# Label rows in chunks of five instead of ten, in twice as many buffers of half the size

## What was changed

A chunk has five label rows (750 KB) instead of ten (1500 KB), so there are 160 chunks instead of 80; each descriptor row is 6000 bytes instead of 12000. Each buffer becomes two halves: 16 buffers instead of 8 during the main stage, 23 instead of 11 after it (five in W7's ring where two were, two in the first factors' room where one was). The distances between chunks in the main stage are 5 and 8 matmuls in turn where they were 13, and 10 where they were 20. Of the chunks after the main stage GpSimd takes two, two, two and one row in turn, where it took four and three.

```diff
-LK = 10
+LK = 5
 LC = K // LK
 CHUNKS = BT * LC
-SBUFS, TBUFS = 8, 11
-MORE = 56
+SBUFS, TBUFS = 16, 23
+MORE = 112
...
-    return 0 if c in LABEL_X else 3 + (1 - c % 2)
+    return 0 if c in LABEL_X else (2, 2, 2, 1)[c % 4]
...
-PREFETCH += [(SUMMED[GROUPS - 1] + 2 + 4 * n, GROUPS - 1) for n in range(SBUFS - 5)] + [(H_AT[BT - 1] + 6, GROUPS - 1)]
+PREFETCH += [(SUMMED[GROUPS - 1] + 2 + 4 * n, GROUPS - 1) for n in range(3)] + [(H_AT[BT - 1] + 6, GROUPS - 1)]
+
+PREFETCH = [(x + 2 * n, j) for x, j in PREFETCH for n in range(2)]
...
-        x = later(x, 13 if c < 2 * LC else 20) if c % LC else max(later(DONE[t], 18), later(x, 14))
+        step = (10 if t == 2 else 8 if c % 2 else 5) if c % LC else 0
+        x = later(x, step) if c % LC else max(later(DONE[t], 18), later(x, 8))
...
-        spare = sb("spare", [P, LK * E])
+        spare = sb("spare", [P, 2 * LK * E])
...
-            n = label_slot(c)[0]
-            n, size = HOMES[n] if n < SBUFS else n, LK * E
-            if n < 6:
-
-                return sflat[:, n * LK * EW:n * LK * EW + size]
-            if n == 6:
-                return early[:, 0:size]
-            if n == 7:
-                return spare[:, :]
-            if n < 10:
-                return rflat[:, (n - 8) * size:(n - 7) * size]
-            return flat1[:, 0:size]
+            n, size = label_slot(c)[0], LK * E
+            if n < SBUFS:
+                home, half = HOMES[n // 2], n % 2 * size
+                if home < 6:
+
+                    return sflat[:, home * 2 * LK * EW + half:home * 2 * LK * EW + half + size]
+                return (early if home == 6 else spare)[:, half:half + size]
+            if n < SBUFS + RAWS:
+                return rflat[:, (n - SBUFS) * size:(n - SBUFS + 1) * size]
+            n -= SBUFS + RAWS
+            return flat1[:, n * size:(n + 1) * size]
...
-                    if sent == SBUFS - 1:
+                    if HOMES[sent // 2] == 6:
                         sp.wait_ge(s_hx, BT)
-                    if HOMES[sent] == SBUFS - 1:
+                    if HOMES[sent // 2] == 7:
```

More of the change, by code:

```diff
@@ L649, in _ @@
                     sp.wait_ge(s_cf, len(TILES))
-                if label_slot(c) == (TBUFS - 1, 1):
+                if label_slot(c) == (SBUFS + RAWS, 1):
                     sp.wait_ge(s_cr, len(TILES))
```

## What the kernel has to compute

```python
e = jnp.stack([tbl_0[ids[:, 0]], ..., tbl_49[ids[:, 49]]], axis=1)       # 512 x 50 x 300
q1 = _attn_pool(x, mask, w1, b1, w2)
q2 = _attn_pool(x, mask, w3, b3, w4)
h = jnp.concatenate([q1, q2], axis=1) @ w5 + b5
f6 = h @ w6 + b6
cross = h[:, iu] * h[:, ju] * g
f7 = cross @ w7 + b7
out8 = jnp.concatenate([f6, f7], axis=1) @ w8 + b8
z = jnp.einsum('bu,bku->bk', out8, label_embedding)                       # labels 512 x 200 x 300, 123 MB
h = jnp.concatenate([z, dense_ctx], axis=1)
h = jnp.maximum(h @ W_top1 + b_top1, 0.0)
h = jnp.maximum(h @ W_top2 + b_top2, 0.0)
y = h @ W_top3
```

## The kernel as it stood

| | |
|---|---|
| time, median of 3 runs (range) | 1068.83 us (1066.85 to 1071.88) |
| profiled execution: its time, its span | 1067.0 us, 1065.0 us |
| TensorE matmul busy | 884.4 us (83%) |
| VectorE busy | 780.1 us (73%) |
| ScalarE busy | 593.0 us (56%) |
| GpSimd busy | 319.0 us (30%) |
| DMA | 331.32 MB, mean 311 GB/s, 91534 packets |

### Profiler output for the unedited kernel

One profiled execution on the slowest core, in us unless ns is written; L12 is line 12 of the kernel. 1 busy time (PEld: TensorE's weight loads), 2 busy tenths in 40 slices (PEclk: granted clock), 3 DMA queues, 4 the chain that ended last, 5 costly groups with the idle time before them and its releaser, 6 DMA issues.

```text
span 1065.0 us, 13152 instructions
## 1 busy us (share of the span) xinstructions
PE 884.4 (83%) x3514; PEld 648.8 (61%) x3514; DVE 780.1 (73%) x2824; ACT 593.0 (56%) x1629; POOL 319.0 (30%) x352
## 2 busy tenths in 40 slices
PE   0575989998999999999979998999999888984212
PEld 0254656776667677677757776777777666662212
DVE  4871997849969889698668871877785646669773
ACT  2643596958666555653224543635434677766543
POOL 7777757453415300001000002000002002225874
PEclk9788999999999999999989999899999999997555
DMA  8645988899756757578999999888989999997993
GB/s 250 239 119 147 353 313 292 282 318 317 243 188 235 217 190 231 219 284 286 350 416 414 416 403 336 304 346 343 365 344 345 411 410 412 409 389 326 423 426 133
DMA packets 91534, 331.32 MB, mean 311 GB/s; under 512 B 12258, under 2 KB 49324, under 8 KB 81220
## 3 DMA queue, kind: packets, MB, share of 16 engines
q1 hardware_dynamic: 78404, 296.86, 74.3%
q0 software_dynamic: 12288, 33.29, 10.6%
q10 hardware_dynamic: 768, 0.34, 0.1%
HBM read 329.45 MB, written 0.95 MB: 310 GB/s over the span
## 4 chain that ended last, share of the span: by engine, by line
PE 49%; DMA 19%; DVE 18%; issue 5%; ACT 4%; POOL 4%; SPq 0%; ACTq 0%; POOLq 0%; DVEq 0%
PE acc L1191 40%; DMA raw<-in_w 10%; DVE early L789 6%; DMA stream<-in_lab 6%; DVE room L741 5%; PE xp L1140 4%; POOL stream L672 4%; DVE cross L819 3%; ACT raw L968 2%; DVE stream L878 2%; ACT xp L912 2%; DMA second<-h_rows 2%; PE xp L1170 1%; PE xp L1250 1%; PE acc L1210 1%
## 5 line engine op out<-in xcount | busy, mean ns | idle before, releaser
L1191 PE MATMUL acc<-raw,cross 128*128 128x300 f32 (+1 forms) x2840 | 745.8, 423 | 51.9 <-ACT raw L968 23.4
L1191 PEld LDWEIGHTS acc<-raw,cross 128*128 128x128 f32 (+1 forms) x2840 | 541.7, 193 | 245.9 <-DVE cross L822 30.9
L968 ACT ACTIVATE raw<-raw,g 128x300 f32<-128x300 f32 (+1 forms) x910 | 410.7, 532 | 252.7 <-DMA raw<-in_w 248.0
L819 DVE TENSOR_TENSOR cross<-first,second 128x640 f32<-128x640 f32 (+1 forms) x276 | 223.1, 827 | 151.6 <-DMA second<-h_rows 110.8
L672 POOL DMA_INDIRECT stream<-in_pair,idx x200 | 200.7, 1003 | 144.8 <-DVE early L789 65.8
L878 DVE CUSTOM_DVE_ANT_0 stream<-stream,xp 128x300 f32<-128x300 f32 x496 | 195.9, 463 | 8.7 <-DMA stream<-in_lab 8.3
L741 DVE SCALAR_TENSOR_TENSOR room<-stream,wsc 128x300 f32<-128x300 f32 x400 | 168.1, 472 | 13.8 <-DMA stream<-in_pair,idx 13.8
L695 POOL DMA_DIRECT2D room<-h_rows x30 | 20.6, 1003 | 439.1 <-DVE cross L831 315.9
L912 ACT ACTIVATE xp<-stream 128x300 f32<-128x300 f32 x200 | 84.2, 421 | 41.4 <-DMA stream<-in_pair,idx 36.4
L707 POOL TENSOR_TENSOR stream<-stream,o 128x300 f32<-128x300 f32 x64 | 55.1, 891 | 122.6 <-DMA stream<-in_lab 117.8
L789 DVE SCALAR_TENSOR_TENSOR early<-stream,room,early 128x301 f32<-128x301 f32 x192 | 91.4, 533 | 0.0
(11 more groups left out here) (91 smaller groups left out, 334.4 us busy)
## 6 DMA issues: line engine op xcount, KB each, us to landing
raw<-in_w SPq DMA_DIRECT2D x190, 750.0 KB, 7.3
stream<-in_lab SPq DMA_DIRECT2D x56, 1500.0 KB, 12.6
spare<-in_lab SPq DMA_DIRECT2D x9, 1500.0 KB, 12.4
early<-in_lab SPq DMA_DIRECT2D x9, 1500.0 KB, 13.8
second<-h_rows SPq DMA_DIRECT2D x46, 256.0 KB
raw<-in_lab SPq DMA_DIRECT2D x4, 1500.0 KB, 27.3
second<-h_rows SPq DMA_DIRECT2D x46, 128.0 KB
stream<-in_pair,idx POOLq DMA_INDIRECT x200, 4.5
```

What stands on the lines that cost most here:

```text
L819: ins = dve.tensor_tensor(cross[:, x % CR, 0:n, :], first[:, t, DG * s:DG * s + n, :], other.unsqueeze(1).broadcast_to([P, n, P]), ALU.mult)
L968: act.activation(tile, tile, ACT.Copy, scale=g[0:rows_of(u, k), DG * u + k:DG * u + k + 1])\
L1191: ins = pe.matmul(acc[:, t, 0:E], cross[0:rows, x % CR, k, :], raw[0:rows, v % RAWS, k * E:(k + 1) * E], start=False, stop=x == DONE[t] an ...
```

## Forecast, written ahead of the run

The prediction took the end to be bound by label bytes over DMA rate plus the last chunk's work. Gains of 2 + 2 + 1.5 less 1.5 us made some 4 us faster: 1064.5 us, range 1055 to 1073.

## Timing with the edit

New time over old: 1.0043, so close to no change.

The changed kernel takes 1073.24 us (median of 20 runs, 1069.58 to 1077.52) where the kernel before took 1068.31 us in the same comparison (median of 20, 1065.43 to 1071.88). The ratio is 1.0043, with a 95% interval of 1.003 to 1.0055: about 4.6 us slower. The profiled execution has a span of 1069.7 us.

The account below looks back on a forecast made before the run.

Parts of the forecast that it names:

- What bounds the end: After the last tile: the end is set by label bytes over DMA rate, plus the work on the last chunk.
- The last chunk: At the end: GpSimd left one row instead of three, ScalarE one sum instead of three; about 2 us gained.
- The pause after the last tile: From 960 to 990 us: buffers free after five rows and half a chunk more room give back about 2 us.
- Distances and shares stay as they were.: Whole change: moves no bytes; per ten rows, distances and the shares of VectorE and GpSimd stay as they were.
- W7 and second factors sooner: From 700 to 880 us: smaller bursts let W7 and second factors land sooner; 1.5 us gained, bounded by TensorE's 7.5 idle us.
- The packets: DMA queues: 10240 more packets, at most 17.6 ns each, 11.3 us over 16 engines; much hides behind TensorE, 1.5 us lost.
- The way to be slower: Where DMA is full: packet cost falls wholly there, 11.3 us less 5.5 gained, about 1075 us; chance of slower 0.15.

## Looking back

### Why the prediction was wrong

The changed kernel took 1073.24 us where 1064.5 were forecast and the kernel before took 1068.31. The main cause of the loss is the halved distance between the chunks, through one thing that it does at the end of the main stage: it leaves 1.5 MB of label loads in SyncE's queue behind the last W7 load where there were 3 MB. The DMA engines, which are full before and after, run dry and stand until ScalarE's first sums after the last product free a label buffer. In both traces they run dry at 960 to 961 us; but the copy of the last result, which those sums wait for, comes at 962.05 us before and at 965.17 us after, so that measured against the work they run dry sooner. Three runs show it. With the old distances back (and with them 500 rows and 3 MB of loads at that place), the changed kernel took 1.001 of the kernel before instead of 1.0043. With only two label loads moved behind the last W7 load, it took 1068.76 us, the time of the kernel before, and its last product came 3.9 us sooner. And the kernel before, with nothing changed but that the last ten rows were not worked beside the pair weights, so that one load of 1500 KB instead of two lay behind the last W7 load, took 1072.85 us, as slow as the whole change. The short packets are the second cause: alone in the kernel before they cost 2.3 us (1.0021, 1.0008 to 1.0034).

Point by point:

- **What bounds the end.** The forecast put the end down to label bytes over DMA rate plus the last chunk's work. That was right: with DMA full the rate fell from 425 to 417 GB/s, the last landing moved from 1049.43 to 1056.98 us, and the span grew by 4.7 us.
- **The last chunk, forecast 2 us gained.** The size was right: from the last landing to the end it is 12.7 instead of 15.6 us in the traces, and 2.4 of these 2.9 us lie in the chunk itself. The way was another one: the forecast left GpSimd one row and ScalarE one sum at the end, but the chain now ends over VectorE's rows of the chunk. In the times less of it shows: the kernel with the distances undone has this gain and stands at 1.001, the kernel before with short packets and twice as many loads has not and stands at 1.0019, and both intervals are about 0.0015 to either side.
- **The pause after the last tile, forecast 2 us gained.** This is the step that failed. It took the pause for a matter of buffers too coarse, freed after ten rows instead of five. But the buffer that the load at the head of the queue waits for is freed by ScalarE, whose sums stand in its program behind the copy of the last batch tile's result; that copy began at 965.17 us, and until then no size of chunk frees anything that is shared. SyncE issues the loads in program order, so the loads behind wait as well: this wait was 15.3 us long in the changed kernel and 11.3 before. What shortens the pause is work for DMA in the queue before it. At the full rate of 425 GB/s before and 417 after, 339 and 303 GB/s from 950 to 985 us mean 7.1 and 9.6 us lost: 2.5 us more, not 2 less. By the DMA share, 0.85 and 0.80, it is 1.7 us more.
- **"Distances and shares stay as they were."** The forecast took this as given. They did so per ten rows, but a second half-chunk is worked 5, 8 or 10 matmuls after the first, its buffer comes free that much later, and rounded to whole steps the new schedule ends with 490 rows instead of 500. At this point of the kernel ten rows are 1.536 MB that can be loaded into the pause or not. To bring the ten rows back alone, in the changed kernel, did not help (1073.2 us): two label loads still stood ahead of the last second factors. With these two held back as well it took 1069.83 us. Where the loads stand counts, and not only how many rows have been worked. That loads ahead of the second factors make the last product late is also seen in the traces: from the second batch tile's result to the fourth's it is 304.1 us in the changed kernel and 300.9 with the two loads behind, 307.2 with 500 rows and 303.1 with the two behind; these are single traces, and two kernels that differ only by the last ten rows are up to 2.3 us apart here.
- **W7 and second factors sooner, forecast 1.5 us gained.** It is not seen as forecast. In the stretch that the forecast went by, 700 to 880 us, TensorE's idle time fell from 7.5 to 5.0 us; but from the second to the fourth batch tile's result it is 304.1 us where it was 305.0, which is within the 2.3 us that traces of nearly the same program differ by. Over the whole program VectorE's waits for second factors are 123.2 us where they were 110.8, and ScalarE's for W7 257.6 where they were 248.0. Why they grew was not tried.
- **The packets, forecast 1.5 us lost.** The mechanism was right and the size too small: 2.3 us alone. The forecast had a price of 17.6 ns a packet, 11.3 us in all; the measured one is 12.2 ns (8.8 us of 16 engines over 11520 packets; 8 to 19 ns by other traces), and more of it shows than the 1.5 us that were taken.
- **The way to be slower, forecast at about 1075 us.** It was the full price of the packets, 11.3 us, on the stretch where DMA is full, less the gains. The measured 1073.24 us lies close to it, but that is luck: the packets alone cost 2.3 us, and the pause, which the forecast had among the gains, became a loss.

How far the pause carries is seen when the loss from 950 to 985 us, 35 us times one less the rate over the full rate (425 GB/s, with short packets 417), is set beside the times, one trace each. The rate can be low while DMA is busy (310 GB/s at a share of 1.01 from 948 to 952 us before the change), so the idle time by the DMA share, 35 us times one less the share, stands beside it:

| kernel | GB/s, 950 to 985 us | lost by rate, us | idle by share, us | time, us |
|---|---|---|---|---|
| before | 339 | 7.1 | 5.3 | 1068.3 |
| before, 490 rows | 290 | 11.1 | 8.8 | 1072.85 |
| before, short packets | 333 | 7.1 | 4.6 | 1070.66 |
| before, short packets, twice as many loads | 328 | 7.5 | 4.9 | 1070.63 |
| before, short packets, 490 rows | 292 | 10.5 | 7.7 | 1074.11 |
| changed | 303 | 9.6 | 7.0 | 1073.24 |
| changed, 500 rows | 299 | 9.9 | 6.7 | 1073.2 |
| changed, two loads held back | 358 | 5.0 | 2.8 | 1068.76 |
| changed, 500 rows, two loads held back | 364 | 4.4 | 1.4 | 1069.83 |
| changed, old distances | 327 | 7.6 | 3.9 | 1069.67 |

Among kernels with the same chunks and packets the times go with the loss by rate: 4.0 us of pause and 4.5 of time in the first two, 3.4 and 3.5 between the kernels with short packets with and without the ten rows, 4.6 and 4.5 between the changed kernel and the one with two loads held back, 5.5 and 3.4 in the pair with 500 rows, 2.0 and 3.6 between the changed kernel and the one with the old distances.

What stays open: from the kernel before to the changed one the ledger is 2.5 (pause) + 2.3 (packets) - 2.9 (last chunk) = 1.9 us if it goes by the pauses of single traces, and 4.6 to 4.9 were measured. By the runs' times it comes nearer: the kernel before with short packets and 490 rows, which has both costs and the old last chunk, took 1.0051 of the kernel before (1.0038 to 1.0065), 5.4 to 5.8 us more. Less the 2.4 to 2.9 us of the last chunk this leaves 1.5 to 2.1 us that the changed kernel has too much, and the two intervals together are about 2 us to either side. So it is not shown that anything more was lost. If it was, the two traces show where, by ScalarE's copies of the batch tiles' results:

```profile
657.07 0.40 ACT L1007 ACTIVATE o<-acc 128x300 f32<-128x300 f32 x1
```

is the second tile's before the change, and after it:

```profile
661.08 0.40 ACT L1009 ACTIVATE o<-acc 128x300 f32<-128x300 f32 x1
```

| part of the span | before, us | changed, us |
|---|---|---|
| to the copy of the second tile's result | 657.1 | 661.1 |
| from there to the copy of the fourth's | 305.0 | 304.1 |
| from there to the last landing | 87.4 | 91.8 |
| from there to the end | 15.6 | 12.7 |

The 4.4 us behind the last product are of the size that the ten rows and the packets have there (3.3 us more than before in the trace with 490 rows alone, 1.9 with short packets alone), and the end gives 2.9 back. Another 4.0 us lie ahead of the second tile's result, far from the pause. Part of them is chance: the kernel before with 490 rows runs the same program up to there, and its trace has this copy at 659.6 us, 2.5 us later. Whether the rest is the price of short packets (661.0 us in the trace of the kernel before with short packets) or of five-row chunks was not tried. It is not the doubled number of loads: ten-row chunks brought by two loads each took 1070.63 us, as with one. Nor does the run that moved two loads prove that the loads behind the last W7 load made the whole loss: it closed the pause further, to 5.0 us, than the 7.1 of the kernel before, and its gain over the changed kernel is a sooner last product.

Two places of the Trainium skill bear on this. Its page "DMA: Bandwidth & Descriptors", section "Anatomy of one DMA — SWDGE (gpsimd) path", says that DMA engines do not wait on semaphores and that any such wait happens on the issuing sequencer before dispatch. The loads here are issued by SyncE and not by GpSimd, and the trace agrees, with the 15.3 us in which SyncE waited for ScalarE while the DMA share fell to 0.01 (964 to 968 us). The same page gives 512 bytes as the smallest transfer for line rate (section "Specifications") and tells of a fixed overhead per packet inside the DMA engine (section "Why small descriptors are slow (HBM only)"). Here the step from 12000 to 6000 bytes, both far above 512, took the rate from 425 to 417 GB/s: a cost per packet is seen, and the rate is not flat above 512 bytes. Whether it is the overhead that the page means, no run here shows.

### What to carry to other kernels

When DMA is full on both sides of a stage's end, look for what it can do during the hand-over: the bytes that lie in the queue behind the stage's last needed load, and that do not wait for the hand-over, are what fills the pause (two loads of 750 KB moved there were worth 4.5 us). Halving the chunks and the distances kept the mean spacing here but halved what lay there, from 3 to 1.5 MB, and the rounding of a schedule can drop a chunk just where it counts; compare the queue's order at the end of the stage, load by load, before forecasting. Smaller chunks shorten a pause only where working a chunk is what frees the buffer; find the instruction that does, and what stands before it in its engine's program.

### What the hardware showed that was not expected

Descriptor rows of 6000 bytes move 417 GB/s where rows of 12000 bytes move 425, at a DMA share of 1.01 to 1.02 in both; that is some 12 ns for each added packet (8 to 19 ns by trace). Twice as many loads of half the size from one queue, with the same packets, cost nothing that the times show (1070.63 and 1070.66 us).
